# Row gathers of a two-layer graph network issued without an index bound

### Which function is being tuned?

```python
h = relu(layernorm(x))
transf = h @ W_node + b_node                      # layer 0
msgs = norm * relu(transf[src] + (edges @ W_edge + b_edge))
x = x + relu(segment_sum(msgs, dst) + relu(transf + root) / receiver_degree)
h = relu(layernorm(x))                            # layer 1
agg = segment_sum((h * deg**-.5)[src], dst) * deg**-.5
out = concat([h, agg]) @ weight + bias
x = x + out / norm2(out)
```

### What was edited?

The helper that issues every row gather of both layers no longer passes a bound on the index (`ROWS - 1`, 50,175) nor the order to skip an index beyond it. The indices, the tables, the order of the gathers and what each waits for and signals stay as they are.

```diff
             def gather(dst, table, col, landed):
                 pool.indirect_dma_start(
                     out=dst, out_offset=None, in_=table,
-                    in_offset=bass.IndirectOffsetOnAxis(ap=col, axis=0),
-                    bounds_check=ROWS - 1, oob_is_err=False).then_inc(landed, 16)
+                    in_offset=bass.IndirectOffsetOnAxis(ap=col, axis=0)).then_inc(landed, 16)
```

### Where does the old version spend its time?

How to read it: one execution, slowest core, us unless ns; L and a number is a source line. 1 busy time by engine, 2 the same in 40 slices (tenths; PEclk the granted TensorE clock), 3 DMA queues, 4 the chain that set the end, 5 groups by cost and what they waited for, 6 DMA issues and landing times. The chain is left out here.

```text
span 1717.3 us, 44213 instructions
## 1 busy us (share of the span) xinstructions
PE 1437.9 (84%) x9646; PEld 1162.9 (68%) x9647; DVE 1267.7 (74%) x4517; ACT 1050.2 (61%) x3570; POOL 909.4 (53%) x984
## 2 busy tenths in 40 slices
PE   7997999999968888878888887168888777777887
PEld 4554777777746666556566665168888777777887
DVE  7778877777775878777777788437777676676877
ACT  0000888888835777767776767336566665566656
POOL 0000000000028888888888886388777777777870
PEclk9998999999979998998999899679998888888998
DMA  3000555555538999999999999514444444444543
GB/s 98 0 0 1 154 160 160 161 163 162 145 95 234 280 271 278 276 268 259 287 266 274 273 272 259 143 49 134 131 140 136 130 130 127 130 127 133 138 130 100
DMA packets 455616, 286.52 MB, mean 167 GB/s; under 512 B 27111, under 2 KB 430320, under 8 KB 455506
## 3 DMA queue, kind: packets, MB, share of 16 engines
q1 hardware_dynamic: 223442, 130.76, 26.9%
q10 hardware_dynamic: 206976, 102.99, 20.5%
q0 software_dynamic: 25088, 51.63, 12.0%
HBM read 182.31 MB, written 102.96 MB: 166 GB/s over the span
## 5 line engine op out<-in xcount | busy, mean ns | idle before, releaser
L996 PEld LDWEIGHTS bank<-ring,pick 128*128 128x128 f32 x3344 | 420.3, 204 | 128.2 <-issue 128.0
L996 PE MATMUL bank<-ring,pick 128*128 x3344 | 440.8, 289 | 57.7 <-DMA ring<-table,idx 31.9
L504 POOL DMA_INDIRECT gath<-table,idx x392 | 427.8, 1091 | 106.3 <-issue 91.0
L504 POOL DMA_INDIRECT ring<-table,idx x392 | 424.1, 1082 | 106.2 <-issue 98.7
L759 DVE TENSOR_TENSOR pick<-iota,rel 128x512 f32<-128x512 f32 x418 | 270.3, 690 | 109.2 <-PE bank L996 86.2
L519 POOL COPY idx<-src_use 128x4 int32 (+1 forms) x196 | 57.3, 293 | 553.4 <-issue 501.2
L916 PE MATMUL bank<-high_hot,low_hot 128*128 128x196 bf16 x1568 | 299.8, 355 | 13.8 <-DVE high_hot L611 13.8
L960 PE MATMUL bank<-w,hT 128*128 128x128 f32 x784 | 166.9, 297 | 105.2 <-issue 93.2
L916 PEld LDWEIGHTS bank<-high_hot,low_hot 128*128 128x128 bf16 x1568 | 173.7, 117 | 111.5 <-DVE high_hot L611 33.9
L960 PEld LDWEIGHTS bank<-w,hT 128*128 128x128 f32 x784 | 130.9, 210 | 109.2 <-issue 104.5
L1225 ACT ACTIVATE agg<-bank,norm 128x128 f32<-128x128 f32 x392 | 111.6, 369 | 113.1 <-PE bank L996 113.1
(11 more groups left out here) (106 smaller groups left out, 2167.1 us busy)
## 6 DMA issues: line engine op xcount, KB each, us to landing
xb<-in_x SPq DMA_DIRECT2D x196, 256.0 KB, 3.0
table<-ya ACTq DMA_DIRECT2D x98, 258.0 KB, 3.7
ya<-table SPq DMA_DIRECT2D x98, 258.0 KB
edge<-in_edgeT SPq DMA_DIRECT2D x98, 256.0 KB
x_dram<-x ACTq DMA_DIRECT2D x98, 256.0 KB
table<-h ACTq DMA_DIRECT2D x98, 256.0 KB
xb<-x_dram SPq DMA_DIRECT2D x98, 256.0 KB, 2.9
out<-x ACTq DMA_DIRECT2D x98, 256.0 KB
```

Of the source, the lines that this page charges most:

```text
L504: pool.indirect_dma_start(out=dst, out_offset=None, in_=table, in_offset=bass.IndirectOffsetOnAxis(ap=col, axis=0), bounds_check=ROWS - 1, ...
L996: return mm(out_bank[:, j * D:(j + 1) * D], pick[:, par, k * T + j, :], ring_flat[:, k * D:][:, bass.ds(place[j], D)], start=j == 0 and k ...
```

### How fast was the old version?

| | |
|---|---|
| median of three runs | 1724.07 us (1721.25 to 1724.87) |
| span of the profiled execution | 1717.3 us (its own time is not recorded apart; the three runs are above) |
| PE busy, share of the span | 1437.9 us, 84% |
| PE weight loads | 1162.9 us, 68% |
| DVE | 1267.7 us, 74% |
| ACT | 1050.2 us, 61% |
| POOL | 909.4 us, 53% |
| DMA of the gathers (software queue) | 25088 packets, 51.63 MB |

### What happened to the run time?

The kernel without the bound takes 1665.68 us (median of four, 1664.68 to 1670.68) against 1722.66 us of the kernel before: 57 us faster.

The account below looks back on a forecast made before the run. The prediction took POOL to set the pace of both layers. Of 63 us saved on POOL it counted 31 us in layer 1 and 16 us in layer 0: 1724 - 47 = 1677, rounded to 1680 us, range 1610 to 1730 us.

Parts of the forecast that it names:

- POOL sets the pace: Both layers: they go at the pace of POOL, 392 gathers a layer taking 562 us, with layer 1 about 582 us.
- Which part of the gather is paid for: Before each gather: 0.30 us of preparation, the bound one of three or four such steps, saving 0.08 us a gather.
- the forecast's 63 us of POOL for that step: Gathers of both layers: leaving out the bound's preparation step saves 0.08 us each, 63 us of POOL over 784 gathers.
- the possibility that the forecast left open: Inside the 1.00 us gather: a comparison per row; if dear, 0.15 us a gather, ending near 1635 us; no chance given.
- Layer 0 gives only half because DMA is full: Layer 0: with DMA at 0.97 and 279 GB/s, only half of the POOL saving counts, 16 us.
- Layer 1 gives everything: Layer 1: with DMA at 0.47, all of its POOL saving shortens the kernel, 31 us.

### Why was the prediction right in size, and where its mechanism failed?

The forecast was 1680 us, in a range of 1610 to 1730, from 47 us of gain; 57 us were measured, to 1665.68 us. The main cause of the outcome is that a bound makes each gather's own execution on POOL about 53 ns longer, 1.00 us against 0.947 us in the median, and POOL sets the pace of both layers: 392 x 0.053 + 392 x 0.052 = 41 us of the 57. Another 16 us of POOL came off gathers that DVE had held up beyond the median.

**POOL sets the pace: right.** With the bound left out in layer 0 alone the kernel was 32.6 us faster, in layer 1 alone 22.3 us, and the gathers' sum fell by 32 and 27 us. POOL is busy for only 53% of the span, because a first stage of some 490 us has no gathers; in a stretch of 48 us of either layer it was busy for 39 and 37 us, and most of the rest was the 0.3 us ahead of each gather. In layer 1 that is not quite all: POOL also waited for PE once in a loop body, 19 us in sum before the change, where the forecast had it go from gather to gather.

**Which part of the gather is paid for: wrong.** The forecast took the 0.30 us between gathers for preparation of which writing the bound was a part, and counted 0.08 us for it. The 0.30 us did not move, while the gather itself got shorter. The bound's register move does exist, one per gather (44213 to 43429 instructions), and all but 12 of them were over before the gather ahead had ended. With the bound held in a register written once, all those moves were gone and the kernel took 1719.64 us, ratio 0.9997 to before. So the move costs nothing, and the forecast's 63 us of POOL for that step were 0. In its place stands the possibility that the forecast left open, work inside the 1.00 us. It goes with the bound and not with the skip: with the bound kept and an out-of-range index made an error, a gather took 1.014 us and the kernel 1729.00 us, against 1724.21 us of the kernel before beside it. That this work is a comparison of each of the 128 indices is inferred from what the option does (53 ns would be 0.4 ns for each row); nothing in the traces looks inside the instruction.

**Layer 0 gives only half because DMA is full: wrong.** The forecast counted 16 us for layer 0 and 31 us for layer 1. Layer 0 gave more than layer 1, 32.6 us against 22.3 us. A DMA share of 0.97 at 279 GB/s before became 1.02 at 297 GB/s after, with the same packets. A share of busy engines near 1 was no proof that nothing more goes through.

**Layer 1 gives everything: wrong by about 6 us.** With the bound left out in layer 1 alone its gathers were 27 us shorter in sum and the stretch only 21 us. What is left is mostly time in which POOL has to wait for PE to free the ring once in a loop body. These waits were there before and grew: 19.3 us in sum before, 24.1 us with the bound left out in layer 1 alone and 24.8 us in the kernel after; in the other traces with the bound in layer 1 and `pick` whole they were 16 to 18 us.

**A term that was not in the sum.** The gathers' sum fell by 57.3 us, 16 us more than the 41 us of the medians. The rest comes from gathers that DVE holds up. Before, 104 gathers of layer 0 and 86 of layer 1 were over 0.1 us above the median, 34 and 31 us in sum; after, 82 and 68, with 25 and 22 us. Laying DVE's operations beside these 190 gathers of before shows what they share: 189 had, 0.13 us after their start, a DVE operation running whose two tensor inputs both lie in SBUF. Read from there the lengths fit: 183 of the 189 exceed the median by what was left of that operation, within 0.03 us. It was the comparison that builds `pick` for 136 of them (46 us of excess), the sum `x<-v,xb` at L805 for 44, all in layer 0 (18 us), and L885 for 9 (1 us). Of the 459 gathers with no such operation at that moment, one was long. It does not work the other way round: 136 of the 325 gathers with such an operation at that moment were not long. For `pick` the cause was tested: with that operation cut to 8 of 128 columns and the bound kept, the excess fell to 7 and 1 us and the kernel took 1649.58 us. For L805 it is the coincidence alone.

The excess goes with the bound in every trace in which `pick` is whole: in layer 0 it is 34 to 37 us in four with the bound and 21 to 25 us in three without it, in layer 1 30 to 32 us and 22 to 23 us. The drop lies beside L805 in layer 0 (18 to 8 us, while `pick` stays at 16 and 17 us) and beside `pick` in layer 1 (30 to 20 us). So a shorter gather meets these operations less often at its start; why it does, and by just this much, was not tested.

The Trainium skill, page "SBUF — State Buffer", section "Who interferes with whom", says that a DVE instruction with two SBUF inputs contends with a GpSimd instruction that reads SBUF. `pick` has two SBUF inputs (`iota` and `rel`), and a gather reads its indices from `idx` in SBUF. By that rule the traces agree: 0.75 us of `pick` beside a long gather against 0.08 us beside the others in layer 0, and 46 us of excess with `pick` at the gather's start against none once it was short. The same section says that `tensor_scalar` can contend by another route, in DVE's two-port modes. The one at L862 runs beside long gathers in layer 1 (0.55 us against 0.03 us), but with `pick` short and L862 as before the excess of layer 1 was 1 us, so no run here shows it to cost anything.

That the sum came out near is luck, errors that cancel: a step that costs nothing was priced at 0.08 us, while the real one was 0.053 us in the median and 0.073 us in the mean; layer 0 was cut by half for a limit that did not hold (16 us counted, 32.6 us measured), and layer 1 was counted too high (31 us against 22.3 us).

### What carries over to other kernels?

Where POOL issues one indirect DMA after another and sets the pace, leave the index bound out once the indices are known to be in range: it was worth 53 ns a gather of 128 rows, 3.3% of this kernel. Look at DVE operations with two SBUF inputs that run as such gathers start as well: they kept POOL 65 us longer in its gathers here, against the 41 us that the bound itself took. Before pricing a removed instruction, ask whether it ran in the gap or under other work; look for the waits that POOL already has; and do not cut a gain for a busy share near 1 without a sign that a higher rate is impossible.

### What did the runs show of the hardware that was not expected?

- A bound with skip: 1.00 us a gather; a bound with error: 1.014 us; no bound: 0.947 us. The 0.30 us between two gathers is the same with and without a bound.
- One register move for each gather, 784 in all, cost nothing measurable (ratio 0.9997, 0.9986 to 1.0008): nearly all of them, 29 ns each, were over before the gather ahead had ended.
- A DVE operation of 0.69 us with both inputs in SBUF, running as a gather started, made it up to 1.5 us long, and 1.76 us in two cases; it lengthened POOL's small copies as well (0.293 us in the mean, 0.210 us with it cut short). Beside L792 and L843, which take one of their two tensors from a PSUM bank, none of 158 gathers was long.
- The DMA engines' share read 0.97 at 279 GB/s, yet 1.02 at 297 GB/s with the same transfers asked for faster.
